# Linear attention: the transposes of a batch's normalised rows one turn later, in the output projection's PSUM bank

## What was changed

Rows of batches 0 to 4 are transposed a turn later, in turns 3 to 7, behind the context transposes and ahead of the query projection, into bank 5. They wait there until the output bias has read bank 5, and the output projection of the same turn waits until ScalarE has copied them. Rows of batches 5 to 7 stay where they were, in bank 7. The wait of the numerators for the copied rows of bank 7 goes away, and ScalarE's copies of batches 0 to 4 move with the transposes, ahead of the output's squares.

```diff
 # ScalarE, turn i
                     relu(i + 1)
                 if i + 2 < B:
                     copy_ctxT(i + 2)
+                if 0 <= i - 3 < B - 3:
+                    copy_hT(i - 3, 2 * B + i - 3, 5)
                 if 0 <= i - 1 < B:
                     out_squares(i - 1)
...
-                if 0 <= i - 2:
+                if B - 3 <= i - 2:
                     copy_hT(i - 2, 2 * B + i - 2, 7)
 # TensorE
             def numerators(b):
...
-                if b >= 3:
-                    need(pe, n_hT, 2 * B + b - 2)
...
             def out_project_c(b):
                 need(pe, c_aT, b + 1)
                 need(pe, c_yb, b)
+                need(pe, n_hT, 2 * B + min(b - 2, B - 3) if b >= 3 else 0)
...
-            def transposes_row(b):
+            def transposes_row(b, bank):
                 need(pe, n_h, 2 * B + b + 1)
-                need(pe, c_att, min(b + 3, B))
+                need(pe, c_yb, b + 3) if bank == 5 else need(pe, c_att, B)
                 need(pe, n_hT, 2 * B + b)
                 for dt in range(ND):
                     for t in range(NT):
-                        last = pe_.transpose(banks[7][:, S * dt + P * t:S * dt + P * t + P],
+                        last = pe_.transpose(banks[bank][:, S * dt + P * t:S * dt + P * t + P],
                                              h_all[:, NT * b + t, P * dt:P * dt + P], ident[:, :])
...
                 if i + 2 < B:
                     turn_ctx(i + 2)
+                if 0 <= i - 3 < B - 3:
+                    transposes_row(i - 3, 5)
...
                     transposes_att(i)
-                if 0 <= i - 2:
-                    transposes_row(i - 2)
+                if B - 3 <= i - 2:
+                    transposes_row(i - 2, 7)
                 if 0 <= i < B:
                     out_project_c(i)
```

## The computation

```python
def _L1_xattn_ref(q, k, v, ...):             # 16 heads of 16
    qh = _split_heads(_layernorm(q @ wq, ln_gamma, ln_beta))
    kh, vh = ...                             # the same with k @ wk and v @ wv
    q_prime = jax.nn.relu(qh) + EPS_K
    k_prime = (jax.nn.relu(kh) + EPS_K) * em
    kv = jnp.einsum('bhnd,bhne->bhde', k_prime, vh)
    z = 1.0 / (jnp.einsum('bhnd,bhd->bhn', q_prime, k_prime.sum(axis=-2)) + EPS_K)
    att = jnp.einsum('bhnd,bhde,bhn->bhne', q_prime, kv, z)
    out = att.reshape(bsz, -1, D_MODEL) @ dense_w + dense_b
    return _layernorm(out, ln_gamma, ln_beta)
...
x = x + jnp.tanh(g_xattn[1]) * _L1_xattn_ref(_layernorm(x), ctx_1024, ctx_1024, ...)
x = x + jnp.tanh(g_ffn[1]) * _L1_ffn_ref(_layernorm(x), gate_w, experts)   # gate_logits = x @ gate_w
```

## The kernel as it stood

| | |
|---|---|
| measured time, median of 3 (lowest to highest) | 819.41 us (818.98 to 819.95) |
| the profiled execution's own time | 820.22 us |
| its span in the trace | 818.5 us |
| busy share: PE, DVE, ACT, POOL | 84%, 58%, 45%, 43% |
| mean granted TensorE clock | 0.94 |
| row transposes (L1067) in the trace | 32, from 641.0 to 722.8 us |
| TensorE idle ahead of them, until `h_all` of L617 (both of its queues) | 35.0 us, 16 times |
| 656 to 670 us: PE, DVE, ACT, POOL busy of 14 us | 11.50, 11.57, 6.91, 7.14 |
| 684 to 698 us: the same | 7.73, 11.23, 3.98, 7.16 |

### Profiler output for the unedited kernel

The page is one execution under the profiler, slowest core; times in us unless marked ns, Lnnn a source line. Parts: engine busy times, 40 slices in busy tenths (PEclk is TensorE's granted clock), DMA queues, the critical chain, the costliest instruction groups (busy, mean ns, idle before and its releaser), DMA issues.

```text
span 818.5 us, 11107 instructions
## 1 busy us (share of the span) xinstructions
PE 688.6 (84%) x3532; PEld 456.7 (56%) x3532; DVE 477.4 (58%) x1288; ACT 367.8 (45%) x958; POOL 353.6 (43%) x511
## 2 busy tenths in 40 slices
PE   1989999999999999999973589999698886752698
PEld 1435555555555555555542467777477775651577
DVE  2455766666566665756452345555357778446942
ACT  1356656556564565646550055555335344100122
POOL 4454464564645746447352345553324454310000
PEclk9999999999999999999997789999999999755799
DMA  8800000000000000000000100003000000000003
GB/s 287 242 2 1 1 0 1 1 1 1 1 0 1 2 1 1 2 1 0 1 2 0 52 1 0 2 1 104 0 1 2 0 1 2 1 0 0 0 1 103
DMA packets 17672, 16.78 MB, mean 21 GB/s; under 512 B 4048, under 2 KB 16592, under 8 KB 17616
## 3 DMA queue, kind: packets, MB, share of 16 engines
q1 hardware_dynamic: 16608, 15.55, 6.1%
q10 hardware_dynamic: 1008, 0.53, 0.2%
HBM read 13.99 MB, written 2.10 MB: 20 GB/s over the span
## 4 chain that ended last, share of the span: by engine, by line
PE 70%; DVE 15%; ACT 6%; POOL 4%; issue 3%; DMA 1%; POOLq 0%; SPq 0%; ACTq 0%; DVEq 0%
PE bank L1687 17%; PE bank L1734 7%; PE bank L1742 6%; PE bank L1757 5%; PE bank L892 4%; PE bank L1766 4%; PE bank L1723 3%; PE bank L937 2%; PE bank L924 2%; PE bank L1145 2%; ACT attn L1592 2%; PE bank L1056 2%; PE bank L1180 2%; PE bank L1154 2%; PE bank L946 2%
## 5 line engine op out<-in xcount | busy, mean ns | idle before, releaser
L1292 POOL TENSOR_SCALAR attn<-attn,recip_a 128x512 f32<-128x512 f32 x128 | 89.0, 708 | 113.8 <-DVE recip_a L1436 113.8
L1592 ACT ACTIVATE attn<-attn,negmax 128x512 f32<-128x512 f32 x128 | 91.4, 715 | 84.8 <-DVE negmax L1430 84.8
L1687 PE MATMUL bank<-arena 128*128 128x512 f32 x256 | 123.1, 611 | 2.6 <-ACT arena L1546 2.6
L1286 POOL TENSOR_TENSOR rnorm<-sumsq,half 128x8 f32<-128x8 f32 x48 | 79.1, 1648 | 46.5 <-DVE sumsq L1412 46.3
L1430 DVE CUSTOM_DVE_ANT_0 attn<-bank,mask_row 128x512 f32<-128x512 f32 x128 | 83.2, 687 | 21.1 <-PE bank L1734 18.7
L1687 PEld LDWEIGHTS bank<-arena 128*128 128x128 f32 x256 | 45.8, 193 | 57.7 <-issue 52.8
L1734 PE MATMUL bank<-arena 64*128 64x512 f32 x256 | 72.3, 641 | 2.1 <-ACT arena L1563 1.9
L1742 PE MATMUL bank<-ident,attn 128*128 128x128 f32 x512 | 67.5, 274 | 4.9 <-DVE probsT L1442 2.5
L1742 PEld LDWEIGHTS bank<-ident,attn 128*128 128x128 f32 x512 | 57.9, 141 | 23.5 <-POOL attn L1292 14.2
L342 POOL TENSOR_TENSOR arena<-arena,recip_b 128x512 f32<-128x512 f32 x32 | 33.3, 1052 | 57.2 <-DVE recip_b L471 57.2
L1442 DVE COPY late<-bank 128x512 f32<-128x512 f32 x32 | 22.0, 688 | 47.3 <-PE bank L1742 26.7
(11 more groups left out here) (216 smaller groups left out, 1495.0 us busy)
## 6 DMA issues: line engine op xcount, KB each, us to landing
head_tab<-in_head_weights SPq DMA_DIRECT2D x1, 3072.0 KB
c_all<-in_ctx SPq DMA_DIRECT2D x4, 512.0 KB, 9.9
x_all<-in_x SPq DMA_DIRECT2D x4, 512.0 KB, 10.1
head_tab<-in_L_ffn_experts SPq DMA_DIRECT2D x1, 2048.0 KB, 8.3
out<-x_all SPq DMA_DIRECT2D x8, 256.0 KB, 2.1
arena<-in_L_xattn_Wkv SPq DMA_DIRECT2D x2, 512.0 KB, 9.7
h_all<-in_L_xattn_Wq SPq DMA_DIRECT2D x1, 512.0 KB, 9.0
h_all<-in_L_xattn_Wo SPq DMA_DIRECT2D x1, 512.0 KB, 13.0
```

Source lines behind the costliest of these rows:

```text
L1286: pool_.tensor_tensor(rnorm[:, i, :], sumsq[:, i, :], half[:, 0:HA], ALU.pow).then_inc(a_rn, 1)
L1292: pool_.tensor_scalar(pr, pr, recip_a[:, n, side:side + 1], 1.0, ALU.mult, ALU.mult)\
L1592: act_.activation(pr, pr, ACT.Exp, bias=negmax[:, n, side:side + 1], scale=-1.0, accum_out=rowsum[:, n, side:side + 1]).then_inc(a_ex, 1)
L1687: last = pe_.matmul(banks[bank][:, :], xT_a[:, k, P * t:P * t + P], w[:, k, :], start=k == 0, stop=k == ND - 1)
```

## On the chip

Change in run time: -0.72%.

The changed kernel took 813.54 us (median; 812.62 to 814.90) against 819.68 us (818.98 to 819.99): 6.14 us less, a ratio of 0.9928 with a 95% interval of 0.9910 to 0.9945. The profiled execution took 812.62 us, with a span of 810.9 us. The mean granted clock is 0.939 as against 0.94, and TensorE is busy for 688.6 us in both: no work went away, waiting did.

A forecast was written before the change was run, and what follows sets the result against it. A loop through TensorE and VectorE was taken to bound the turns, neither engine alone. Three steady turns at 0.9 us (2.7) plus two at 1.8 us (3.6) make 6.3 us of 819.4: 813.0 us, range 809.5 to 816.3.

The forecast's parts named there:

- The steady turns: Three middle turns of 13.68 us: each saves 0.9 us of the projection's 1.8 us earlier start, 2.7 us together.
- The split of the 0.9 us: VectorE's keys gain some 0.5 us, held by GpSimd's inverse roots ending at 658.81; its queries gain about 0.4 us.
- The first turn: First of the five turns with moved transposes: should give the whole 1.8 us.
- the turn behind it: Turn after the first of the five: counted among the three steady ones, saving 0.9 us.
- The last turn: The turn at 696.78, where no keys are left: should give the whole 1.8 us.
- ScalarE's copy in idle time: ScalarE's moved copy of the transposed rows sits in idle time; no loss was counted for it.
- The way to the other side: TensorE waits for the output bias every turn, its clock falls in steady turns: about 822 us; slower by over 0.2%: 0.03.
- The way to a weaker gain: GpSimd's roots hold VectorE's keys in all five turns: near 816.5 us; no chance of its own given.

## Looking back

### Why the prediction was right

**The main cause.** The gain came from the order on one engine. TensorE's output projection needs nothing of the normalised rows, but the instructions that transpose them stood ahead of it, and they waited for VectorE's normalisation near the end of its turn. VectorE in turn waited for the projection. With nothing but these two blocks swapped on TensorE, in the old turn and the old bank, the kernel took 812.73 us against 820.5 us beside it (ratio 0.9870 to 0.9920). That is the whole gain: the change with all its parts took 813.54 us. With the change in place and only the wait for VectorE's rows put back ahead of the projection, it took 819.27 us. The Trainium skill says of TensorE ("PSUM — Partial Sum Buffer", section "Engine vs sequencer instructions") that matmuls start and complete in program order; the trace agrees: in the kernel before, ScalarE's copy, the only input that the projection lacked, had ended at 654.89 us, and the projection behind the waiting transposes started at 656.84.

**The time.** 813.0 us was predicted, 813.54 measured, inside the range of 809.5 to 816.3. The sum was 6.3 us: 1.8 for the first turn that normalises rows, 0.9 for each of three steady turns behind it, 1.8 for the last. The medians differ by 6.14 us, and the turns of the two traces, from projection to projection, by 6.98.

**The steady turns.** 0.9 us each was predicted, out of 1.8: VectorE's keys would gain only 0.5, because they need GpSimd's inverse roots, and its queries 0.4 more. Measured were 0.83 and 1.08 us in the two turns in which the clock stayed at 1.00 before and after. That GpSimd limits the turn is right: after the change VectorE waits 1.43 us for GpSimd ahead of the keys, where it had waited 1.53 us for the projection. With GpSimd's roots moved ahead of an addition of 1.32 us that waited for nothing, the turn went from 12.85 to 12.23 us and the kernel to 809.53 us. The same section of the Trainium skill's "PSUM — Partial Sum Buffer" says that GpSimd's queue is strictly first in, first out; this run agrees: GpSimd then sat idle for 0.61 us until ScalarE had the squares for the roots, with the addition behind them.

The split of the 0.9 us was wrong, and that its sum fits is luck. The keys wait for the copy that ends GpSimd's block (L395, at 659.21 us before the change), and not for the roots' end at 658.81. From VectorE's scaled output (L604) to the keys (L542) it took 5.55 us before and 5.43 after, a gain of 0.12 and not 0.5; from the keys to the queries (L553) 2.67 us before and 1.98 after, a gain of 0.69 and not 0.4, since the wait of 0.62 us went whole. The lines of the kernel before,

```profile
653.83 0.87 DVE L604 SCALAR_TENSOR_TENSOR arena<-arena,sq_y,gated_rows 128x256 f32<-128x256 f32 x2
...
659.02 0.19 POOL L395 COPY arena<-em_cols 128x8 f32<-128x8 f32 x1
...
659.38 0.86 DVE L542 SCALAR_TENSOR_TENSOR arena<-bank,sq_kv,norm_rows 128x256 f32<-128x256 f32 x2
...
662.05 0.43 DVE L553 TENSOR_SCALAR arena<-arena 128x512 f32<-128x512 f32 x1 [0.62 <-ACT arena L817]
```

and of the changed kernel:

```profile
650.67 0.88 DVE L604 SCALAR_TENSOR_TENSOR arena<-arena,sq_y,gated_rows 128x256 f32<-128x256 f32 x2
...
656.10 0.88 DVE L542 SCALAR_TENSOR_TENSOR arena<-bank,sq_kv,norm_rows 128x256 f32<-128x256 f32 x2 [1.43 <-POOL arena L395]
...
658.08 0.42 DVE L553 TENSOR_SCALAR arena<-arena 128x512 f32<-128x512 f32 x1
```

**The first turn.** 1.8 us was predicted for the turn that first normalises rows, 1.90 measured.

**The term that was mis-sized: the turn behind it.** The turn that follows the first one was counted as steady, at 0.9 us, and saved 2.50. Its length was 15.35 us before, not 13.68: TensorE had sat idle for 2.54 us before the row transposes, and its projection then took 3.00 us for what takes 1.99, with the granted clock at 0.84 in those 6 us. With the change the idle time was 1.14 us and the clock 1.00. With the wait put back in the first of the five turns alone, its projection took 2.95 us in the traced execution and the turn behind it was 1.04 us longer than with the change; of the three kernels traced with the wait in that turn the clock fell there in all, of the three without it in none. The prediction spoke of the clock only as a way to lose; the old wait had already been paying for it.

**The last turn.** 1.8 us was predicted at the end and 1.64 came, but 0.93 us was given back in the turn after, which the prediction left out. The projection of turn 6 took 3.68 us (0.56 of the clock granted between 689 and 693 us), against 3.10 (0.61 between 697 and 701 us); why the clock was lower is not shown. And ScalarE's moved copy stands ahead of the output's squares: in turn 7 it waited until 696.76 us for transposes behind the numerators (L1037, done at 696.28), and the squares, whose input the output bias had finished at 693.50, came after it:

```profile
694.31 1.97 PE L1037 MATMUL bank<-arena 128*128 128x256 f32 x8
...
696.76 0.66 ACT L1582 ACTIVATE hT_all<-bank 128x256 f32<-128x256 f32 x2 [7.72 <-PE bank L1068]
697.30 0.42 ACT L831 ACTIVATE arena<-arena 128x256 f16<-128x256 f32 x1
...
699.39 0.88 DVE L604 SCALAR_TENSOR_TENSOR arena<-arena,sq_y,gated_rows 128x256 f32<-128x256 f32 x2 [0.25 <-POOL sq_y L376]
```

So the scaled output (L604) started 3.11 us after the numerators' end, where the kernel before and the kernel with the order alone altered, which keep ScalarE's order, took 2.77. The two delays, 0.58 and 0.34 us, make up the 0.93. The rows of batches 5 to 7 keep the old order, so turn 7's projection still waits for them, as before. The prediction had ScalarE's copy in idle time, which holds for the steady turns only. The two misses, 1.6 us more and 0.93 us less, partly cancel: that the total came out so near is in part luck.

**The way to the other side,** a new wait of TensorE for the output bias with a lower clock, at about 822 us, did not happen: the moved transposes started without any idle time before them in the steady turns, and the clock stayed at 1.00 there. The way to a weaker gain, near 816.5 us if GpSimd's roots held the keys in all five turns, had its condition in the four that have keys (VectorE waited 1.43 or 1.44 us for GpSimd ahead of them in turns 2 to 5) and not its time: the queries and the clock gave what the keys did not.

**What stays open.** With the wait put back in the first turn alone the kernel's executions spread from 814.13 to 821.30 us, so what that wait costs was not settled. In the traced one, of 820.99 us, the clock stayed low through the logits and numerators of turn 7 and that turn took 17.76 us instead of 13.74. Why one wait 50 us earlier goes with that was not found.

### What to carry to other kernels

When a block that waits for a late producer stands ahead of one whose inputs are ready, look at what the second block releases: if the producer itself waits for that, the order alone closes a loop, and a swap of the two costs no buffer and no later turn. Count the gain by the next wait in the loop, here GpSimd's roots, and not by the idle time removed: 1.8 us of earlier start was worth 0.8 to 1.1 us a turn until GpSimd's order was altered too. Check each turn's length before multiplying one by the number of turns; here the turn behind the first and the turn behind the last had costs of their own.

### What the runs showed of the hardware that was not expected

A gap of 2 to 3 us ahead of a short run of matmuls was in some turns followed by the lower clock, and this reached into the next turn. In turn 2, gaps of 2.54 us (the kernel before) and of 2.67 and 2.67 us (the wait put back in all its turns, and in turn 2 alone) were followed by a projection of 3.00, 2.83 and 2.95 us, and gaps of 1.14 and 0.80 us by one of 1.99. But gaps of 2.18 and 2.48 us in later turns of the kernel before left the clock at 1.00, while one of 2.14 us in turn 5 of the kernel with the wait put back was followed by a projection of 3.59 us. The length of the gap alone doesn't decide. The granted clock in these traces stands at 1.00 in the steady stretches and 0.50 in the slowest, 2.4 and 1.2 GHz. The Trainium skill ("TensorE: Matmul & The Clock Gate", section "Part 1: The HAM clock gate") gives the same two levels for an idle and a busy TensorE.
